# Decays, scans and VectorE's weighings state by state, each state in a PSUM bank of its own

## What was changed

The four PSUM banks that held two pairs now hold four single states, one in each bank. Two Exp instructions make a slot's decays as before, but each (now of 387 columns both) signals its own state. VectorE scans each state by an instruction of 387 columns in place of one of 779 for the pair, and weighs each by an instruction of 256 columns in place of one of 512 for the pair. ScalarE waits, ahead of each decay, for the state that held that bank four states earlier, not for the pair. GpSimd's weighing and ScalarE's copy out still take pairs. Semaphore counts are doubled where needed, and a clearing of five columns of the dBx buffers at the start goes.

```diff
-        decay_at = lambda g: g % 2 * 1024
-        decay = [ps[:, i * 1024:i * 1024 + T + LIVE] for i in range(2)]
+        state = lambda n, e: (2 * n + e) % STATE_BANKS * 512          # STATE_BANKS = 4
...
                 def decays(n):
...
-                    if n >= 2:
-
-                        if weigher(n - 2) == "act":
-                            pack(n - 2)
-                            act.wait_ge(packed_ready, so_far("act", n - 2))
-                        elif weigher(n - 2) == "pool":
-                            act.wait_ge(scan_done, n - 1)
-                        else:
-                            act.wait_ge(hc_ready, so_far("dve", n - 2))
                     for e in range(2):
+
+                        m, half = divmod(2 * n + e - STATE_BANKS, 2)
+                        if m >= 0 and weigher(m) == "act":
+                            if so_far("act", m) > packs[0]:
+                                pack(m)
+                                packs[0] += 1
+                            act.wait_ge(packed_ready, so_far("act", m))
+                        elif m >= 0 and weigher(m) == "pool":
+                            act.wait_ge(scan_done, 2 * m + half + 1)
+                        elif m >= 0:
+                            act.wait_ge(hc_ready, 2 * so_far("dve", m) - 1 + half)
                         c = W_A + j * NST + 2 * g + e
-                        ins = nc.scalar.activation(decay[g % 2][:, e * T:e * T + (T, LIVE)[e]], blk(dt[t % 2], j)[:, 0:(T, LIVE)[e]], ACT.Exp, scale=w[scan_of(t)][:, c:c + 1])
-                    ins.then_inc(decay_ready, 1)
+                        nc.scalar.activation(ps[:, state(n, e):state(n, e) + LIVE], blk(dt[t % 2], j)[:, 0:LIVE], ACT.Exp,
+                                             scale=w[scan_of(t)][:, c:c + 1]).then_inc(decay_ready, 1)
...
                 def scan(n):
-                    g = n % GP
-                    h = decay[g % 2]
-                    dve.wait_ge(decay_ready, n + 1)
-                    dve.wait_ge(dbx_ready, n + 1)
-                    dst = h
-                    if weigher(n) == "pool":
-
-                        q = so_far("pool", n) - 1
-                        upto(dve, pc_ready, q + 1 - HS_RING)
-                        dst = hs[q % HS_RING][:, 0:T + LIVE]
-                    nc.vector.tensor_tensor_scan(dst, h, dbx[n % BX_RING][:, 0:T + LIVE], 0.0, ALU.mult, ALU.add).then_inc(scan_done, 1)
+                    for e in range(2):
+                        h = ps[:, state(n, e):state(n, e) + LIVE]
+                        dst = h
+                        dve.wait_ge(decay_ready, 2 * n + e + 1)
+                        if e == 0:
+                            dve.wait_ge(dbx_ready, n + 1)
+                        if weigher(n) == "pool":
+
+                            q = so_far("pool", n) - 1
+                            if e == 0:
+                                upto(dve, pc_ready, q + 1 - HS_RING)
+                            dst = hs[q % HS_RING][:, e * T:e * T + LIVE]
+                        nc.vector.tensor_tensor_scan(dst, h, dbx[n % BX_RING][:, e * T:e * T + LIVE], 0.0, ALU.mult, ALU.add).then_inc(scan_done, 1)
 
                 def weigh(n):
                     t, g = n // SLOTS, n % GP
                     dve.wait_ge(c_loaded[g], 16 * t + 16)
                     upto(dve, sums_done, n + 1 - HC_RING)
-                    dve.wait_ge(scan_done, n + 1)
-                    nc.vector.tensor_tensor(hc[n % HC_RING][:, :], view(ps, decay_at(g), states), view(c_all, 2 * g * NEEDED, packed), ALU.mult).then_inc(hc_ready, 1)
+                    for e in range(2):
+                        dve.wait_ge(scan_done, 2 * n + e + 1)
+                        nc.vector.tensor_tensor(view(hc[n % HC_RING], e * NEEDED, [[1, NEEDED]]), view(ps, state(n, e), NEED),
+                                                view(c_all, (2 * g + e) * NEEDED, [[1, NEEDED]]), ALU.mult).then_inc(hc_ready, 1)
```

More of the change, by code:

```diff
@@ L343, in due @@
     return [name for name, at in SCHEDULE.items() if at[engine] == n]
-WORK_FROM, WORK_BANKS = 5, 3
+STATE_BANKS = 4
+Y_BANK, WORK_FROM, WORK_BANKS = STATE_BANKS, STATE_BANKS + 1, 7 - STATE_BANKS
 BX_RING, HC_RING, HS_RING = 4, 7, 2
@@ L378, in mambas @@
         bank = lambda i: ps[:, i * 512:(i + 1) * 512]
-        decay_at = lambda g: g % 2 * 1024
-        decay = [ps[:, i * 1024:i * 1024 + T + LIVE] for i in range(2)]
-        y_ps = bank(4)
+        state = lambda n, e: (2 * n + e) % STATE_BANKS * 512
+        y_ps = bank(Y_BANK)
         work = [bank(WORK_FROM + i) for i in range(WORK_BANKS)]
@@ L425, in mambas @@
         seqs = lambda ap: ap.rearrange("p (s t) -> p s t", t=SEQ)
-        states = [[T, 2]] + NEED
+        states, in_banks = [[T, 2]] + NEED, [[512, 2]] + NEED
         live = [[T, 2], [1, LIVE]]
@@ L492, in spread_bc @@
                         if g >= 0:
-                            upto(sp, hc_ready, so_far("dve", SLOTS * t + g - GP))
+                            upto(sp, hc_ready, 2 * so_far("dve", SLOTS * t + g - GP))
                             upto(sp, pc_ready, so_far("pool", SLOTS * t + g - GP))
@@ L698, in sums @@
                     else:
-                        pe.wait_ge(hc_ready, so_far("dve", n))
+                        pe.wait_ge(hc_ready, 2 * so_far("dve", n))
                     for e in range(2):
@@ L757, in _ @@
             def _(act):
+                packs = [0]
                 def take(item):
@@ L762, in pack @@
                 def pack(n):
-                    act.wait_ge(scan_done, n + 1)
+                    act.wait_ge(scan_done, 2 * n + 2)
                     upto(act, sums_done, n + 1 - HC_RING)
-                    nc.scalar.copy(view(hc[n % HC_RING], 0, packed), view(ps, decay_at(n % GP), states)).then_inc(packed_ready, 1)
+                    nc.scalar.copy(view(hc[n % HC_RING], 0, packed), view(ps, state(n, 0), in_banks)).then_inc(packed_ready, 1)
                 def weigh(n):
@@ L1021, in make_dbx @@
                         pool.wait_ge(b_loaded[g], 16 * t + 16)
-                    upto(pool, scan_done, n + 1 - BX_RING)
+                    upto(pool, scan_done, 2 * (n + 1 - BX_RING))
                     nc.gpsimd.tensor_tensor(view(dbx[n % BX_RING], 0, live), view(dtx, j * T, [[0, 2], [1, LIVE]]),
@@ L1029, in weigh @@
                     upto(pool, sums_done, n + 1 - HC_RING)
-                    pool.wait_ge(scan_done, n + 1)
+                    pool.wait_ge(scan_done, 2 * n + 2)
                     nc.gpsimd.tensor_tensor(hc[n % HC_RING][:, :], view(hs[(so_far("pool", n) - 1) % HS_RING], 0, states),
                                             view(c_all, 2 * g * NEEDED, packed), ALU.mult).then_inc(pc_ready, 1)
-                for i in range(BX_RING):
-                    nc.gpsimd.memset(dbx[i][:, LIVE:T], 0.0)
                 nc.gpsimd.memset(restart[:, :], RESTART).then_inc(restart_set, 1)
```

## The computation

```python
# layer 0: a residual attention block of 1x1 convolutions, folded in the kernel into one 256x256 map
# layer 1: two Mambas over sequences of 56 tokens (rows, then the same data read the other way)
def _mamba(u, ...):                       # D_INNER = 512, D_STATE = 16
    ...
    x = silu(xc); xdbl = x @ xp_w.T
    dt = softplus(xdbl[..., :DT_RANK] @ dt_w.T + dt_b)
    Bm, Cm = xdbl[..., DT_RANK:DT_RANK + D_STATE], xdbl[..., DT_RANK + D_STATE:]
    dA = exp(dt[..., None] * A)                           # the decay, 16 states of each channel
    dBx = (dt * x)[..., None] * Bm[:, :, None, :]
    def step(h, inp):
        a, bx, c = inp
        h = a * h + bx                                    # the scan
        return (h, einsum('bdn,bn->bd', h, c))            # the weighing by C, summed over the states
    ...
    y = (ys + x * Dp) * silu(z)
    return y @ out_w.T
```

## The kernel as it stood

| | |
|---|---|
| median of three runs | 1405.13 us |
| the profiled execution: its own time, its span | 1406.75 us, 1404.9 us |
| VectorE busy | 1134.0 us (81%), 953 instructions |
| GpSimd busy | 1131.1 us (81%) |
| TensorE matmuls busy | 1093.5 us (78%) |
| ScalarE busy | 1021.8 us (73%) |
| between 610 and 930 us (320 us): VectorE, GpSimd, ScalarE, TensorE busy | 284.5, 292.3, 262.1, 255.8 us |
| the chain that ended last | VectorE 30%, ScalarE 27%, issue 14%, TensorE 13%, GpSimd 5% of the span |
| between 210 and 1330 us: ScalarE's decays waited for VectorE's weighings | 136.7 us in 138 waits |
| same stretch: GpSimd's dBx waited for VectorE's scans | 77.9 and 10.1 us in 77 waits |

### Profiler output for the unedited kernel

One profiled execution on the slowest core, in us unless ns is written; L12 is line 12 of the kernel. 1 busy time (PEld: TensorE's weight loads), 2 busy tenths in 40 slices (PEclk: granted clock), 3 DMA queues, 4 the chain that ended last, 5 costly groups with the idle time before them and its releaser, 6 DMA issues.

```text
span 1404.9 us, 15403 instructions; the slowest of 8 cores (1394.7 to 1404.9 us)
## 1 busy us (share of the span) xinstructions
PE 1093.5 (78%) x4654; PEld 744.0 (53%) x4654; DVE 1134.0 (81%) x953; ACT 1021.8 (73%) x2050; POOL 1131.1 (81%) x681
## 2 busy tenths in 40 slices
PE   4877768788786878787787878788978888788565
PEld 3633445555555555565555555555646555555453
DVE  2410789898988889898889888998989898988993
ACT  0024686878778787878887788878788887887671
POOL 0001889898998989898989989898989899898990
PEclk9887889888898979898798989997999889897779
DMA  8242425060706043341506061443416070604202
GB/s 213 95 150 87 94 55 110 21 151 1 172 1 156 16 99 74 65 108 33 140 0 172 1 135 50 99 87 60 125 25 161 1 179 1 162 6 100 67 8 93
DMA packets 74514, 118.55 MB, mean 84 GB/s; under 512 B 7104, under 2 KB 55360, under 8 KB 74048
## 3 DMA queue, kind: packets, MB, share of 16 engines
q1 hardware_dynamic: 73344, 114.37, 33.4%
q10 hardware_dynamic: 1088, 3.21, 0.9%
HBM read 107.65 MB, written 9.90 MB: 84 GB/s over the span
## 4 chain that ended last, share of the span: by engine, by line
DVE 30%; ACT 27%; issue 14%; PE 13%; POOL 5%; DMA 2%; SPq 1%; DVEq 1%; ACTq 0%; POOLq 0%
DVE mamba_ps L954 21%; ACT mamba_ps L796 9%; DVE hs L954 7%; ACT hc L778 4%; POOL dbx L1023 4%; PE mamba_ps L569 3%; PE mamba_ps L577 2%; ACT hc L766 2%; DVE hc L961 2%; PE mamba_ps L702 2%; ACT x L839 2%; ACT L839 1%; ACT L847 1%; ACT L846 1%; PE mamba_ps L556 1%
## 5 line engine op out<-in xcount | busy, mean ns | idle before, releaser
L1023 POOL TENSOR_TENSOR dbx<-dtx,b_all 128x774 f32<-128x774 f32 x512 | 925.7, 1833 | 105.4 <-DVE hs L954 84.4
L954 DVE TENSOR_TENSOR_SCAN mamba_ps<-mamba_ps,dbx 128x779 f32<-128x779 f32 x384 | 678.0, 1773 | 45.2 <-POOL dbx L1023 40.2
L796 ACT ACTIVATE mamba_ps<-dt,w 128x392 f32<-128x392 f32 (+1 forms) x1024 | 559.8, 586 | 181.2 <-DVE hc L961 157.8
L702 PE MATMUL mamba_ps<-ident,hc 128*128 128x128 f32 x1728 | 272.9, 299 | 77.2 <-ACT ytr L859 56.0
L954 DVE TENSOR_TENSOR_SCAN hs<-mamba_ps,dbx 128x779 f32<-128x779 f32 x128 | 226.9, 1773 | 91.7 <-ACT mamba_ps L796 89.8
L702 PEld LDWEIGHTS mamba_ps<-ident,hc 128*128 128x128 f32 x1728 | 222.0, 154 | 142.0 <-ACT ytr L859 68.0
L961 DVE TENSOR_TENSOR hc<-mamba_ps,c_all 128x512 f32<-128x512 f32 x304 | 209.7, 690 | 41.1 <-DMA c_all<-bc_scratch 6.7
L569 PE MATMUL mamba_ps<-x,taps 128*128 128x392 f32 (+3 forms) x512 | 179.1, 493 | 6.8 <-ACT x L813 6.8
L1031 POOL TENSOR_TENSOR hc<-hs,c_all 128x512 f32<-128x512 f32 x128 | 158.7, 1240 | 1.0 <-DMA c_all<-bc_scratch 1.0
L569 PEld LDWEIGHTS mamba_ps<-x,taps 128*128 128x128 f32 x512 | 96.0, 195 | 65.8 <-ACT x L813 9.4
L556 PE MATMUL mamba_ps<-u,w 128*128 128x392 f32 x256 | 101.9, 534 | 34.9 <-ACT x L813 30.0
(11 more groups left out here) (94 smaller groups left out, 1077.7 us busy)
## 6 DMA issues: line engine op xcount, KB each, us to landing
b_all<-bc_scratch SPq DMA_DIRECT2D x128, 392.0 KB, 6.1
c_all<-bc_scratch SPq DMA_DIRECT2D x128, 256.0 KB, 8.8
utok<-u_image SPq DMA_DIRECT2D x16, 392.0 KB
y_scratch<-ytok SPq DMA_DIRECT2D x16, 256.0 KB, 2.3
w<-in_w SPq DMA_DIRECT2D x2, 1932.0 KB, 13.7
u_image<-uo SPq DMA_DIRECT2D x7, 448.0 KB, 2.7
xb<-in_x ACTq DMA_DIRECT2D x2, 896.0 KB, 23.7
part<-u_image SPq DMA_DIRECT2D x1, 1792.0 KB, 9.3
```

The costliest lines, as they stand in the source:

```text
L702: ins = nc.tensor.matmul(y_ps[:, c * 128:(c + 1) * 128], hc[n % HC_RING][:, e * NEEDED + c * 128:e * NEEDED + (c + 1) * 128], ident[:, :], ...
L796: ins = nc.scalar.activation(decay[g % 2][:, e * T:e * T + (T, LIVE)[e]], blk(dt[t % 2], j)[:, 0:(T, LIVE)[e]], ACT.Exp, scale=w[scan_of(t ...
L954: nc.vector.tensor_tensor_scan(dst, h, dbx[n % BX_RING][:, 0:T + LIVE], 0.0, ALU.mult, ALU.add).then_inc(scan_done, 1)
L1023: nc.gpsimd.tensor_tensor(view(dbx[n % BX_RING], 0, live), view(dtx, j * T, [[0, 2], [1, LIVE]]), view(b_all, 2 * g * T, live), ALU.mult). ...
```

## Expected

The prediction took VectorE and GpSimd, both near 90% busy and coupled through small rings, to bound the kernel. Terms of -26 and -30 us made -56, counted as -37 because GpSimd limits the sum: 1368 us, range 1325 to 1412.

## Timing with the edit

Run time went down by 3.0%.

The changed kernel took 1378.78 us (median; before in the same runs 1406.93 us). The ratio of its time to the kernel before is 0.970, with a 95% interval of 0.963 to 0.977; by the ratio that is about 43 us of 1405. Two of the four executions behind that median were slow ones, in which one die showed a lower clock (1389 and 1443 us), and the ratio compares fast executions alone: 1357 to 1368 us against 1404 to 1409 us.

A forecast was written before the change was run, and what follows sets the result against it.

The forecast's parts named there:

- The strongest way to the slower side: VectorE scan's fixed part 250 ns or more adds 128 us, about 80 returned, near 1450 us; slower by over 2% 0.09.
- The first term: VectorE's slots: those it weighs fall from 2.52 to 2.40 us, others rise from 1.69 to 1.74; about -26 us.
- The second term: VectorE's stops for ScalarE's decays: about 0.7 us more slack each, a third of 89.8 us taken off, -30 us.
- The limit by GpSimd: GpSimd's own work, 1131 us, is unchanged; only part of its 88 us of waits can go, so -56 counts as -37.

## Looking back

### Why the prediction was right, with a gain read off the wrong row

The prediction gave 1368 us, 37 us less than before. It added up 26 us from VectorE's own order and 30 us from shorter waits for ScalarE's decays, and counted 37 of these 56 us because GpSimd would limit the sum. Measured was a gain of 3.0%, about 43 us by the ratio.

**The main cause.** The kernel is faster by 3.0% because ScalarE and VectorE hand over single states, in both directions, while VectorE's order has no weighing that waits for the instruction just ahead of it. With VectorE's single instructions kept and the hand-over put back to pairs, the kernel took 0.997 of the time before; with only VectorE's start after one decay added to that, 0.976; with only ScalarE's release bank by bank added, 0.983; with both, 0.970. With both kept, but the first weighing made to wait again for both scans, it took 0.988.

**Splitting costs little VectorE time.** The prediction said that two scans take about 950 ns each, two weighings 408 each, and that busy time overstates them, as an instruction that waits for nothing starts 80 to 90 ns before the one ahead of it ends. Measured: 950 and 410 ns, and 2.36 us from start to start of a weighed slot where 2.40 were worked out (2.52 before), 1.72 for another where 1.74 were (1.69 before). The prediction also said that the busy time would rise by about 100 us. Added up one by one, the durations did rise by 103 us (768 x 0.950 + 256 x 0.945 + 608 x 0.410 against 512 x 1.773 + 304 x 0.690), but the busy time of the profile, which counts an overlap once, rose by only 3.4 us, from 1134.0 to 1137.4. That remark of the prediction holds for the first way of counting alone; no term of its sum rested on it. The strongest way to the slower side, a fixed part of a scan of 250 ns or more, did not happen: two scans started one after the other took 0.03 us more than one for the pair.

The Trainium skill, in "VectorE: DVE Perf Modes", section "The TRN2 errata", gives (N+151)/0.96 ns for a float32 tensor_tensor, and advises tiles of 512 elements or more because each instruction pays a fixed cost. The trace agrees on the duration at N = 512 (690 ns); carried down to N = 256 the formula gives an estimate of 424 ns, and the trace has 410. Splitting only the weighing, in the kernel before, cost 0.9%, so the advice holds for that part taken alone. It did not decide the whole change: what a split adds from start to start is 0.03 us for a pair of scans here (1.72 against 1.69) and 0.05 for a pair of weighings (0.65 against 0.60), and a stop behind a dependency is about 0.22 us.

**The first term, VectorE's order, -26 us.** Its mechanism was right: the idle time ahead of the weighings went from 41.1 to 3.9 us, and came back to 39.5 when the first weighing was made to wait for both scans. Its worth depended on what the prediction counted as a separate term. Alone, with the hand-over by pairs, it gave 0.3%, about 4 us, since VectorE came earlier to the places where it waits for ScalarE's decays, and those waits (ahead of scans into SBUF) rose from 91.7 to 105.1 us. With the hand-over by states in place, taking the stop away gave 1.8 points, about 26 us.

**The second term, the waits for ScalarE, -30 us, is the step that missed.** The prediction allowed about 0.7 us more slack at each stop and took a third off VectorE's 89.8 us of waits for decays. That row fell by 9 us, to 81.0, and the mean of such a stop between 210 and 1280 us from 1.87 to 1.69 us (82.1 us in 44 stops, 72.8 in 43). Yet the hand-over was worth 2.7 points, 38 us, on top of VectorE's order. At the longest stop that was read in one step VectorE now starts 0.62 us after ScalarE begins its decays, not 1.13, but the stop grew from 3.50 to 4.03 us because VectorE reached it earlier: what VectorE had gained elsewhere went into this wait. The row doesn't follow the time in the other kernels either: VectorE's idle time ahead of its scans into SBUF was 92.3 us with the release put back to pairs (ratio 0.976), 90.9 with the start put back to pairs (0.983), and only 44.4 with the stop ahead of the weighing put back (0.988). ScalarE's idle time ahead of the decays fell much further, from 181.2 to 96.5 us, but that is not the gain either, since other waits of ScalarE grew: from 11.4 to 29.4 and from 12.7 to 25.9 us ahead of two kinds of evictions of TensorE's results, and from 23.8 to 40.1 ahead of its copies of pairs.

**The two terms have no sizes of their own.** With VectorE's order first they are worth 4 and 38 us; with the hand-over first, 17 (1.2 points, the stop still there) and 26. The prediction gave each one size, 26 and 30, and added them. That the total came within 6 us of the measured one is partly luck: the cut from 56 to 37 us had a reason, GpSimd, but no row gave its size.

**The limit by GpSimd.** Here the prediction named the right path. GpSimd's work stayed the same (1131.1 and 1130.5 us), and its idle time ahead of dBx fell from 105.4 to 57.8 us. This row goes with the time in every kernel that was profiled:

| kernel | span | GpSimd idle ahead of dBx | the rest of the span |
|---|---|---|---|
| changed | 1366.5 us | 57.8 us | 1308.7 us |
| changed, release by pairs | 1371.4 us | 70.0 us | 1301.4 us |
| changed, start by pairs | 1380.3 us | 78.7 us | 1301.6 us |
| changed, stop ahead of the weighing | 1384.7 us | 83.8 us | 1300.9 us |
| changed, both hand-overs by pairs | 1396.7 us | 99.7 us | 1297.0 us |
| before | 1404.9 us | 105.4 us | 1299.5 us |
| before, weighing split | 1419.8 us | 115.3 us | 1304.5 us |
| changed, scan and weighing in turn | 1461.7 us | 155.1 us | 1306.6 us |

The spans differ by up to 95 us and the rest by 12. So, within those 12 us, each kernel gains or loses what GpSimd waits less or more ahead of dBx, most of it for a scan to free a buffer. No run made GpSimd's work shorter, so its part in setting the time is read from these rows and was not tried by itself. GpSimd is now busy for 912.2 of the 960 us between 290 and 1250 us, so little is left on this path while its work stays as it is.

### What to carry to other kernels

Where two engines pass work through two buffers, let each pass the smallest part that the other can use, both ways: consumer's start and producer's release each gave a part here, and an idle row that hardly changes does not say that nothing was gained. To price such a change, look for the engine whose own work stays the same and whose waits stand in one row (here GpSimd's ahead of dBx), and price parts that act on the same waits together. On VectorE, put an independent instruction between a result and its use (scan, scan, weighing, weighing); the same instructions as scan, weighing, scan, weighing were 6.9 points slower. The Trainium skill, "Perfetto Trace Analysis", section "Optimizing Scalar/DVE Operations", names both sides: group operations where the engine is saturated, break them up where it is not and yet holds up others. Here VectorE was 81% busy over the span before, splitting its weighing alone lost 0.9%, and splitting with the hand-over gained 3.0%.

### What the runs showed of the hardware

- A VectorE instruction that waits for the one just ahead of it starts 0.13 to 0.14 us after that one's end; one that waits for nothing recent starts 0.08 to 0.09 us before it. The difference is about 0.22 us. With one such stop ahead of two weighings the mean of a weighing was also longer, 419 against 410 ns. Two such stops in each of 304 slots (scan, weighing, scan, weighing) are 134 us of VectorE time, and that order was 97 us slower than the changed kernel (6.9 points of 1405). The Trainium skill, "VectorE: DVE Perf Modes", section "The DRAIN you can't avoid", reports that a semaphore after each of eight copies cost nothing; a wait on the instruction just ahead did cost time in these traces.
- A scan took 1773 ns for 779 columns and 950 for 387. Taken as a fixed part and a part per column, which two lengths alone can't test, that is an estimate of (1773 - 950) / 392 = 2.10 ns a column and 950 - 387 x 2.10 = 137 ns fixed.
- In the profiled execution of the changed kernel the cores' spans followed their granted clocks: 1342.7 us at 0.898, 1366.5 us at 0.873. TensorE was not the busiest engine on either (80% of the span on the slower one). Why a core of lower clock ends later was not tried.
- Release by halves in the old layout, where the second state of a pair begins in the bank of the first, was not tried. The Trainium skill, "PSUM — Partial Sum Buffer", section "PSUM bank collisions raise a hardware error", states that two engines must not access one bank in the same partitions at the same time, even at other addresses; no run here shows it. By that page a bank for each state is what allows ScalarE to write one state while VectorE still reads the other.
